# Delta stage: where the first head pair's V is convolved, silued and transposed

## The diff under test

The first pair's V gets its own tile `vc_first` and its own semaphores for the convolution and the silu. Its two convolutions (one was in the first turn, one at the start of the second) are issued in slots (2, 2) and (3, 1) of the second turn, the silus in (3, 0) and (3, 2), the transposes in (4, 1) and (5, 0), and the copies of the transposed V in (5, 1) and (6, 0). The high split of the next D_F2 weights moves one slot ahead, to (0, 0). The second pair's V takes no longer wait for the first pair's transposes.

```diff
-    LIN_FIRST = (... (3, 0), (3, 1), (L + 1, 1), (L + 1, 2), (7, 0), (7, 1))
+    LIN_FIRST = (... (3, 0), (3, 1), (L + 4, 1), (L + 5, 0), (7, 0), (7, 1))
-    TAKE_FIRST = (... (4, 2), (5, 0), (L + 1, 2), (L + 2, 0), (7, 0), (7, 1))
+    TAKE_FIRST = (... (4, 2), (5, 0), (L + 5, 1), (L + 6, 0), (7, 0), (7, 1))
-    SILU_FIRST = ((3, 1), (4, 0), (1, 2), (2, 1), (L, 0), (L, 2))
+    SILU_FIRST = ((3, 1), (4, 0), (1, 2), (2, 1), (L + 3, 0), (L + 3, 2))
-    CONV_FIRST = ((1, 0), (1, 1), (0, 1), (0, 2), (2, 0), (L, 1))
+    CONV_FIRST = ((1, 0), (1, 1), (0, 1), (0, 2), (L + 2, 2), (L + 3, 1))
-    SPLIT_HIGH_FIRST = {(0, 2): D_G, (6, 0): D_Q, (6, 2): D_K, (7, 2): D_V, (L, 1): D_F2}
+    SPLIT_HIGH_FIRST = {(0, 2): D_G, (6, 0): D_Q, (6, 2): D_K, (7, 2): D_V, (L, 0): D_F2}
...
+    def late(i, n):
+
+        return i == 0 and n >= V0
...
+    def topped(i, table, n):
+
+        return PB if i == 0 and table[n] == max(table[0:V0]) else 0
...
-        yk, vc = XN, sb("vc", [P, PB, T])
+        yk, vc, vc_first = XN, sb("vc", [P, PB, T]), sb("vc_first", [P, PB, T])
...
+        def convolved(i, n):
+
+            return (first_conv, conv_of(i, n)) if late(i, n) else a_conv.at(i, conv_of(i, n))
+
+        def silud(i, n):
+            return (first_silu, silu_of(i, n)) if late(i, n) else a_silu.at(i, silu_of(i, n))
+
+        def v_of(i, b):
+
+            return (vc_first if i == 0 else vc)[:, b, :]
...
-                    if m == 2:
+                    if m == 2 and i > 1:
                         act.wait_ge(*values_turned(i - 1, b))
-                    body = (yq, yk, vc)[m][:, b, :]
+                    body = (yq[:, b, :], yk[:, b, :], v_of(i, b))[m]
...
-                    act.wait_ge(*a_conv.at(i, conv_of(i, n)))
-                    body = (yq, yk, vc)[m][:, b, :]
-                    nc.scalar.activation(body, body, ACT.Silu).then_inc(a_silu.sem, 1)
+                    act.wait_ge(*convolved(i, n))
+                    body = (yq[:, b, :], yk[:, b, :], v_of(i, b))[m]
+                    nc.scalar.activation(body, body, ACT.Silu).then_inc(first_silu if late(i, n) else a_silu.sem, 1 + topped(i, SILU_FIRST, n))
```

More of the change, by code:

```diff
@@ L1268, in delta_stage @@
     L = STEPS
-    LIN_FIRST = ((0, 2), (1, 0), (0, 0), (0, 1), (2, 0), (2, 1), (1, 1), (1, 2), (3, 2), (4, 0), (3, 0), (3, 1), (L + 1, 1), (L + 1, 2), (7, 0), (7, 1))
-    TAKE_FIRST = ((0, 2), (1, 0), (0, 0), (0, 1), (3, 0), (3, 2), (2, 0), (2, 2), (5, 1), (5, 2), (4, 2), (5, 0), (L + 1, 2), (L + 2, 0), (7, 0), (7, 1))
-    SILU_FIRST = ((3, 1), (4, 0), (1, 2), (2, 1), (L, 0), (L, 2))
+    LIN_FIRST = ((0, 2), (1, 0), (0, 0), (0, 1), (2, 0), (2, 1), (1, 1), (1, 2), (3, 2), (4, 0), (3, 0), (3, 1), (L + 4, 1), (L + 5, 0), (7, 0), (7, 1))
+    TAKE_FIRST = ((0, 2), (1, 0), (0, 0), (0, 1), (3, 0), (3, 2), (2, 0), (2, 2), (5, 1), (5, 2), (4, 2), (5, 0), (L + 5, 1), (L + 6, 0), (7, 0), (7, 1))
+    SILU_FIRST = ((3, 1), (4, 0), (1, 2), (2, 1), (L + 3, 0), (L + 3, 2))
     SOFT_FIRST = ((4, 1), (6, 1))
@@ L1307, in root_of @@
         return place(of(i, TAKE, TAKE_FIRST)[QS0:VT0], n) + 1
+    def late(i, n):
+        return i == 0 and n >= V0
     def conv_of(i, n):
-        return TAPS * (place(of(i, CONV, CONV_FIRST), n) + 1)
+        if late(i, n):
+            return TAPS * (n - V0 + 1)
+        return TAPS * (place(of(i, CONV, CONV_FIRST), n) + 1) + topped(i, CONV_FIRST, n) * TAPS
     def silu_of(i, n):
-        return place(of(i, SILU, SILU_FIRST), n) + 1
+        if late(i, n):
+            return n - V0 + 1
+        return place(of(i, SILU, SILU_FIRST), n) + 1 + topped(i, SILU_FIRST, n)
+    def topped(i, table, n):
+        return PB if i == 0 and table[n] == max(table[0:V0]) else 0
     def square_of(i, n):
@@ L1387, in delta_stage @@
         mask_in, cleared = signals("dl_mask_in"), signals("dl_cleared")
-        first_turned, first_values = signals("dl_first_turned"), signals("dl_first_values")
+        first_conv, first_silu, first_turned, first_values = (signals("dl_first_" + n) for n in ("conv", "silu", "turned", "values"))
         ln = Norm(nc, K, signals, "ln2", X, XN, True, EPS5, (norm[:, 0:KC], norm[:, KC], norm[:, KC + 1], None), bank_k + bank_t + [bank_c[0]], mask_padding=True, parts=parts)
@@ L1476, in _ @@
                     sp.wait_ge(*a_conv.at(i - 1))
+                    if i == 1:
+                        sp.wait_ge(first_conv, PB * TAPS)
                     W.load_columns(sp, i + 1)
@@ L1514, in A @@
                     if e0 in (QS0, KS0):
-                        pe.wait_ge(*a_conv.at(i, conv_of(i, e - QS0)))
+                        pe.wait_ge(*convolved(i, e - QS0))
                     if e0 == GT0:
@@ L1540, in A @@
                 else:
-                    pe.wait_ge(*a_silu.at(i, silu_of(i, V0 + b)))
+                    pe.wait_ge(*silud(i, V0 + b))
                     for c in range(NC_):
-                        mm = nc.tensor.transpose(out[:, c * P:(c + 1) * P], vc[:, b, c * P:(c + 1) * P], eye)
+                        mm = nc.tensor.transpose(out[:, c * P:(c + 1) * P], v_of(i, b)[:, c * P:(c + 1) * P], eye)
                 mm.then_inc(first_turned if i == 0 and e0 == VT0 else a_lin.sem, weight_of(i, e))
@@ L1939, in A @@
                         dve.wait_ge(*W.columns_of(i))
-                    body = (yq, yk, vc)[m][:, b, :]
+                    body = (yq[:, b, :], yk[:, b, :], v_of(i, b))[m]
+                    conv_sem, more = first_conv if late(i, n) else a_conv.sem, topped(i, CONV_FIRST, n) * TAPS
                     taps = (H_CQ, H_CK, H_CV)[m]
@@ L1945, in A @@
                         if d > 1:
-                            dve.wait_ge(*a_conv.at(i, conv_of(i, n) - TAPS + d - 1))
+                            dve.wait_ge(conv_sem, a_conv.at(i, 0)[1] * (not late(i, n)) + conv_of(i, n) - topped(i, CONV_FIRST, n) * TAPS - TAPS + d - 1)
                         tap = cols[:, b, taps + KTAPS - 1 - d:taps + KTAPS - d]
                         if m == 0:
-                            nc.vector.scalar_tensor_tensor(body, x[:, QPAD - d:QPAD - d + HALF_T], tap, body, ALU.mult, ALU.add).then_inc(a_conv.sem, 1)
+                            nc.vector.scalar_tensor_tensor(body, x[:, QPAD - d:QPAD - d + HALF_T], tap, body, ALU.mult, ALU.add).then_inc(conv_sem, 1 + (d == TAPS) * more)
                         else:
-                            nc.vector.scalar_tensor_tensor(body[:, d:T], x[:, 0:T - d], tap, body[:, d:T], ALU.mult, ALU.add).then_inc(a_conv.sem, 1)
+                            nc.vector.scalar_tensor_tensor(body[:, d:T], x[:, 0:T - d], tap, body[:, d:T], ALU.mult, ALU.add).then_inc(conv_sem, 1 + (d == TAPS) * more)
                 if at in split_low:
```

## What the kernel has to compute

```python
def _short_conv(x, w):                       # 4 taps along the tokens, then silu
    K = w.shape[1]
    T = x.shape[1]
    xp = jnp.pad(x, ((0, 0), (K - 1, 0), (0, 0)))
    y = sum((xp[:, i:i + T, :] * w[:, i] for i in range(K)))
    return jax.nn.silu(y)
...
q = _short_conv(x @ Wq, conv_q)
k = _short_conv(x @ Wk, conv_k)
v = _short_conv(x @ Wv, conv_v)
...
def step(S, inp):
    q_t, k_t, v_t, ge_t, b_t = inp
    S = S * ge_t[..., None]
    kv = jnp.einsum('bhk,bhkv->bhv', k_t, S)
    upd = (v_t - kv) * b_t[..., None]
    S = S + jnp.einsum('bhk,bhv->bhkv', k_t, upd)
    o_t = jnp.einsum('bhk,bhkv->bhv', q_t, S) * scale
    return (S, o_t)
```

## Where the time went without the edit

| | before |
|---|---|
| median of 3 runs | 910.65 us (908.71 to 910.92) |
| profiled execution, its own time | 911.87 us |
| profiled span (slowest core) | 909.7 us |
| TensorE (PE) busy | 843.3 us, 93% |
| VectorE (DVE) busy | 612.2 us, 67% |
| ScalarE (ACT) busy | 567.4 us, 62% |
| GpSimd (POOL) busy | 500.6 us, 55% |
| first instruction of the second turn on VectorE's V convolution | 417.59 us |

### Profiler output for the unedited kernel

The page is one execution under the profiler, slowest core; times in us unless marked ns, Lnnn a source line. Parts: engine busy times, 40 slices in busy tenths (PEclk is TensorE's granted clock), DMA queues, the critical chain, the costliest instruction groups (busy, mean ns, idle before and its releaser), DMA issues. The chain is left out here.

```text
span 909.7 us, 15882 instructions; the slowest of 8 cores (903.2 to 909.7 us)
## 1 busy us (share of the span) xinstructions
PE 843.3 (93%) x4924; PEld 686.4 (75%) x4924; DVE 612.2 (67%) x1295; ACT 567.4 (62%) x1278; POOL 500.6 (55%) x642
## 2 busy tenths in 40 slices
PE   7978999999979999996899999999999999999997
PEld 4436777777657888755788888888888888888776
DVE  4544555555545988678788787888878879765431
ACT  3955555555436666584676867768677686873542
POOL 0113444555414865236678687787877778677300
PEclk9979999999999999996999999999999999999999
DMA  7010454111022222052101002010020201000000
GB/s 231 0 47 31 148 196 160 48 46 48 1 84 55 79 66 58 11 150 89 54 23 56 1 25 65 25 65 2 24 66 24 66 1 36 2 13 1 2 0 12
DMA packets 20417, 48.02 MB, mean 53 GB/s; under 512 B 4688, under 2 KB 8272, under 8 KB 19440
## 3 DMA queue, kind: packets, MB, share of 16 engines
q1 hardware_dynamic: 20336, 47.02, 16.5%
HBM read 46.68 MB, written 0.33 MB: 52 GB/s over the span
## 5 line engine op out<-in xcount | busy, mean ns | idle before, releaser
L2147 POOL TENSOR_TENSOR dl_sides<-dl_sides,dl_dec 128x512 f32<-128x512 f32 x112 | 140.3, 1253 | 75.9 <-PE dl_k L1570 75.9
L1570 PE MATMUL dl_k<-dl_sides 128*128 128x128 f32 (+1 forms) x896 | 112.1, 278 | 2.2 <-POOL dl_sides L2147 1.2
L1570 PEld LDWEIGHTS dl_k<-dl_sides 128*128 128x128 f32 x896 | 108.7, 195 | 4.4 <-POOL dl_sides L2147 1.4
L1534 PE MATMUL dl_a<-XN_part,dl_w_part 128*128 128x512 f32 (+2 forms) x360 | 80.7, 362 | 10.5 <-DVE dl_yq L1949 8.6
L763 POOL TENSOR_TENSOR att_prob<-att_prob,att_inv 128x128 f32<-128x128 f32 (+1 forms) x64 | 45.6, 719 | 69.2 <-DVE att_inv L794 69.2
L1842 ACT ACTIVATE dl_z<-dl_t 64x128 f32<-64x128 f32 x192 | 52.1, 271 | 34.3 <-PE dl_t L1596 30.6
L1534 PEld LDWEIGHTS dl_a<-XN_part,dl_w_part 128*128 128x128 f32 x360 | 56.7, 194 | 20.6 <-DVE dl_yq L1949 10.2
L2028 DVE TENSOR_TENSOR dl_tm<-dl_tm,dl_t 128x256 f32<-128x256 f32 x112 | 46.6, 416 | 36.0 <-PE dl_t L1605 34.9
L1122 POOL TENSOR_TENSOR moe_up_part<-moe_up,moe_up_part 128x512 fp32r<-128x512 f32 x25 | 35.9, 1439 | 52.8 <-ACT moe_up_part L1063 52.8
L1596 PEld LDWEIGHTS dl_t<-dl_tm,dl_mt 128*128 128x128 f32 x384 | 48.0, 191 | 15.0 <-issue 11.3
L788 DVE CUSTOM_DVE_ANT_0 att_s<-att_s,causal 128x128 f32<-128x128 f32 (+1 forms) x64 | 31.9, 498 | 38.3 <-PE att_s L569 37.1
(11 more groups left out here) (348 smaller groups left out, 2272.9 us busy)
## 6 DMA issues: line engine op xcount, KB each, us to landing
dw_proj<-in_delta_w SPq DMA_DIRECT2D x8, 1152.0 KB, 5.5
att_w<-in_attn_w SPq DMA_DIRECT2D x16, 512.0 KB, 4.7
moe_up<-in_ff_up SPq DMA_DIRECT2D x5, 1024.0 KB, 7.8
dl_beta<-beta_rows SPq DMA_DIRECT2D x16, 256.0 KB, 3.4
moe_down<-in_ff_down SPq DMA_DIRECT2D x5, 512.0 KB, 8.6
dw_out<-in_delta_w SPq DMA_DIRECT2D x8, 256.0 KB, 5.4
moe_share<-route_rows SPq DMA_DIRECT2D x8, 256.0 KB, 3.4
moe_up<-in_ff_up SPq DMA_DIRECT2D x1, 1280.0 KB, 9.5
```

The source lines that it names most:

```text
L1534: mm = nc.tensor.matmul(out[:, 0:width], w_parts[w][:, b, (KC * m + c) * P:(KC * m + c + 1) * P], rhs(x, c), start=n == 0, stop=n == len(p ...
L1570: mm = nc.tensor.matmul(bank_k[b][:, c * CH:c * CH + reads * HALF], ks[p][:, at], second, start=True, stop=True)
L2147: nc.gpsimd.tensor_tensor(both, both, bcast(d.rearrange("p n two -> p two n"), 3, half), ALU.mult).then_inc(b_kd.sem, 1)
```

## Expected

VectorE's program-order queue was taken to decide TensorE's next projection in the second turn's first half, ScalarE bounding the start after the change. Terms -1.7 + 2.3 + 0.1 + 0.6 + 0.5 = +1.8 us, about +1.3 after absorption: 912.0 us, range 908.8 to 915.0.

## Timing with the edit

The edit hardly moved the run time (+0.34%).

The changed kernel takes 912.38 us (median of 12 runs) beside 909.55 us of the kernel before (median of 12): a ratio of 1.0034, interval 1.0022 to 1.0046, so 2.8 us by the medians or about 0.3% slower; the interval is 2.0 to 4.2 us. Two of the 12 runs, at 985 and 1006 us, were disturbed on one half of the chip and are left out of the ratio; the median of the other ten is 912.0 us, 2.5 us above the kernel before.

What follows compares the result with a forecast made beforehand.

Steps and rivals of the forecast that it cites:

- The gain at the start: Start of second turn: VectorE's 2.31 us V block leaves TensorE's wait for Q taps; gain 1.6 to 2.3 us, likeliest 1.7.
- the transposes that leave this stretch: Start of second turn: first pair's V transposes, 0.60 us a block, leave a stretch that VectorE bounds.
- The V block that leaves the first turn: First turn: one V block leaves where VectorE then waits for ScalarE anyway; gain nothing.
- The chain ahead of the second pair's last V chain: Middle of second turn: first added 2.31 us chain lands in VectorE's gapless queue, TensorE already waiting 1.79 us; +2.3 us.
- The second chain, in (3, 1): Second turn: second added 2.31 us chain fills VectorE's 2.32 us wait at 446.60 us; nothing or a few tenths.
- The clock, put at +0.5 us: Second turn, 445 to 447 us: granted clock already 0.50; a wait 2.3 us longer holds it low longer; +0.5 us.
- The rival that was named: Longer wait at 441 us keeps half clock a level or two, some 2 us more, 914.5 us; slower by over 0.3%: 0.27.
- The late part, put at +0.6 us for the transposes: Later in second turn: V transposes, 0.60 us a block, go where TensorE is nearly full; +0.6 us.
- ScalarE's silus: Second turn: silus come as late as VectorE does, but before TensorE needs the next copies.
- "A part will be absorbed by later gaps.": After the sum: later gaps absorb part of the +1.8 us, leaving about +1.3 us, within 0.3%.
- The forecast's own sum of 1.8 us: All terms together: -1.7 + 2.3 + 0.1 + 0.6 + 0.5 = +1.8 us, before absorption by later gaps.

## Afterwards

### Why the prediction was right in its sign and near in its time, and which steps missed

The forecast was 912.0 us, a little slower, and the time was 912.38 us, against 909.55 us for the kernel before. It was given 0.57 to stay within 0.3% and 0.27 to be slower than that; at a ratio of 1.0034 it is just beyond the mark, on the slower side. That the forecast time lies so near is in part luck: it was 1.3 us above a kernel before of 910.65 us (3 runs), which 12 runs put at 909.55 us, and the change cost 2.8 us (2.5 us with the median of its ten fastest runs), about twice the forecast.

**The main cause of the outcome.** The three-step multiply-add chain of the first pair's V that was put into slot (2, 2) of the second turn (step 2, its last slot) lengthens TensorE's critical wait there and brings half clock behind it. It costs 2.8 us of the second turn, more than the 2.1 us that the change wins at the turn's start; the silus, transposes and copies of that V, which now run later in the turn (the late part), cost 1.1 us more. The chain's cost is shown by moving that one chain: with the first V block convolved in the first turn again and the second in slot (3, 1), the second turn took 54.7 us; with the second in slot (2, 2) instead, the same work one slot apart, it took 57.5 us; the changed kernel takes 57.6 and the kernel before 55.6.

**The gain at the start, put at 1.7 us.** Near in size, but half of it is another thing than was said. TensorE's wait fell from 6.66 to 4.84 us, 1.8 us, as forecast, and the first level result (the first update of `dl_tm`) came 2.1 us earlier by the medians. But of these 2.1 us only 1.0 is there where TensorE's clock runs alike. Counted from VectorE's first `dl_bt` multiply of the turn, the clock is back at full speed after 5.6 to 8.1 us on the 16 cores of two traces of the changed kernel, and on those of the kernel before after 7.3 and 7.9 us on two cores and 8.8 to 14.1 us on the rest. Where it is back at 7.3 us in both, the first level result stands at 17.9 us before and 16.9 after. The other 1.1 us goes with the clock, which comes back sooner behind the shorter wait; the prediction had not counted it, and it is read from the traces, not isolated. It said that the transposes that leave this stretch bring nothing, since VectorE bounds it. That holds: with the convolutions left in place and only silus, transposes and copies made late, the first level result came at 17.9 to 18.0 us on the cores where the clock is back after 7.3 to 7.5 us, no sooner than the 17.9 us of the kernel before. The V block that leaves the first turn was put at nothing, and that turn is as long as before.

**The chain ahead of the second pair's last V chain, put at +2.3 us.** Right in mechanism and size: the wait grew from 1.09 us on a usual core of before to 3.32 us, which is 2.2 us.

**The second chain, in (3, 1), said to be free or nearly.** Right: leaving it out there moved the turn by 0.1 us at most, and without it VectorE stood idle 2.58 us at that place.

**The clock, put at +0.5 us, and read wrongly.** The prediction saw the granted clock at 0.50 in the middle of the turn before the change and spoke of a fall that lasts longer. That row came from the slowest core, the only one of 16 (two traces) on which it fell there. On a usual core (14 of 16; on the other two the fall came earlier, behind a wait of 2.6 us) the change brings the fall itself: a wait of 3.32 us, then half clock for about 3.4 us, with level groups of 1.9 us for 1.07 and 1.30. With spare matmuls in the wait the clock stayed at 1.00 and the turn went from 57.6 to 56.8 us: the fall is worth 0.8 us. With the 1.1 us that the clock gives back at the turn's start, the clock favours the change on the whole by these figures, and the forecast had it as a loss. The rival that was named, a turn slower by some 2 us more through half clock for a level or two, is that same fall at 0.8 us. The Trainium skill, "TensorE: Matmul & The Clock Gate", section "What's actually happening", says that the gate knows two levels, chosen by how busy the engine has just been; the trace agrees, with 1.00 and 0.50. The Trainium skill, on the same page, section "HAM oscillation — how this bites in real kernels", tells of a matmul loop in which each wait for a transfer between bursts brings the slow level back; here a wait of 3.32 us for VectorE was followed by it, and with 2.11 us of matmuls in that wait it was not.

**The late part, put at +0.6 us for the transposes.** The term was mis-sized: 1.1 us, and half of it is not TensorE's. From the second level result (level 1) to the end of the turn the kernel took 29.4 us before and 30.5 after, 30.3 with the first V block convolved in the first turn again, and 30.3 with the spare matmuls, so about 0.2 of the 1.1 us is the clock. The largest piece, 0.6 us, is between levels 3 and 4. The changed kernel's timeline there (core 5):

```profile
457.45 0.72 ACT L1842 ACTIVATE dl_dec<-dl_soft,dl_nega 128x512 f32<-128x512 f32 x1
...
458.08 0.58 ACT L1791 ACTIVATE dl_vtok<-dl_c 128x512 f32<-128x512 f32 x1
458.56 0.65 ACT L1854 ACTIVATE dl_ts<-dl_t 128x256 f32<-128x256 f32 x2
...
459.07 1.13 PE L1621 MATMUL dl_t<-dl_tm,dl_mt 128*128 128x128 f32 x8 [1.13 <-ACT dl_ts L1854]
```

and ScalarE's timeline of the kernel before (core 4):

```profile
455.96 0.72 ACT L1817 ACTIVATE dl_dec<-dl_soft,dl_nega 128x512 f32<-128x512 f32 x1
456.59 0.64 ACT L1829 ACTIVATE dl_ts<-dl_t 128x256 f32<-128x256 f32 x2
```

The copy of the transposed V, 0.58 us, stands in ScalarE's queue just ahead of the `dl_ts` copies that the next level's matmuls need; TensorE waits 1.13 us for them, for 0.28 us before. The prediction had priced TensorE's share and not asked in which place of ScalarE's queue the copies land; it had only said that ScalarE's silus come before TensorE needs what follows. No run moved that copy alone, so this piece is read from the timelines, not isolated.

**"A part will be absorbed by later gaps."** This step failed. The six turns behind the second take 336.3 us before and 336.4 after: a turn's length is a chain of its own, and what is lost in one is not won back.

**The sum.** In the second turn: -2.1 (start), +3.0 (first to second level result, of which 0.6 is the clock and the rest the chain), +1.1 (late part), which is 2.0 us, and 57.6 against 55.6 is what was measured. The forecast's own sum of 1.8 us is near because its misses cancel: it had too little gain at the start, too little for the clock's fall and too little for the late part. On cores where the clock is back at full speed after 7.3 to 7.6 us, the turn is 54.5 us in the kernel before (one core), 57.5 to 57.6 us in the changed one and 54.7 to 54.8 us with the first V block back in the first turn: at a like clock the change costs 3.0 us of the turn, and that block's return all but cancels it.

The measured time is 2.8 us longer, or 2.0 to 4.2 us by the interval of the ratio, so the turn's 2.0 us lies at the edge of that. The mean of the eight cores tells more than the slowest: 907.9 us over ten runs of the changed kernel and 904.9 us over 31 of the kernel before, 3.0 us more (95% interval 0.6 either way). One more cause can be read, though it was not isolated. A second fall of the clock, in the last turn, costs 1.5 us on a core that it hits; it hit 2 of 16 cores before and 6 of 16 after, which makes 0.4 us of the mean. The rest, 0.6 us, is no larger than the uncertainty and stays open. Which core is the slowest is set by such falls as well: in both traces of the changed kernel it is one that was hit (98.7 and 98.6 us from the last pair's first `dl_bt` to the end, for 97.0 to 97.2), in one of the two of the kernel before likewise, and the kernel with the first V block back in the first turn lost its shorter turn to them (up to 101.4 us).

### What to carry to other kernels

Moving work out of one wait is worth only what the place it is moved to leaves over: here one slot was full and cost 2.8 us of the turn, the next had 2.3 to 2.6 us of idle time on VectorE and cost 0.1 us at most, and the first turn, where one block had been, cost nothing (19.2 us from its first Q tap to its end with the block or without). Ask of each engine's queue which instruction stands right behind the new one and who waits for that. Read more than the slowest core before pricing a clock, and compare cores on which the clock rises and falls at the same places, or a gain of the clock is taken for one of the edit: lay the same marks along all cores, since a difference of 2 us that is clear in a median of marks is hard to see in whole times.

### What the runs showed of the hardware that was not expected

The granted clock makes cores that run the same program differ by more than the change does. The second turn of the kernel before took 54.5 to 55.8 us on 15 cores and 59.4 us on one, by when the clock fell and rose and for how long. One more fall to half for 3.4 us costs 0.8 us where it was suppressed in the second turn and 1.5 us in the last turn (98.6 us for 97.1); 10.2 us at half cost 4.3 us there (101.4 us). The falls in the last turn came 400 us behind the change, in code that it does not touch: on 2 of 16 cores of the kernel before, and on 18 of 48 of the changed kernel and its variants. In all of them, changed or not, it came on the cores whose last turn began at certain moments against the clock's own earlier changes (20 of 20 in that band, none of 44 outside), so it is where the code stands in time that decides. Whether the change makes a hit more likely stays open.
